# Two experts' remainders in one block of 128 rows, 68 blocks in place of 71

### What is the reference?

```python
def ffn(h, Wr, W1, W2):                      # 4096 tokens of 128, 8 experts of 128 x 512 x 128
    g = softmax(h @ Wr)
    top2_w, top2_idx = top_k(g, 2)
    top2_w = top2_w / sum(top2_w)
    hid = relu(einsum('bsh,ehf->bsef', h, W1))
    expert_out = einsum('bsef,efh->bseh', hid, W2)
    return sum(take_along_axis(expert_out, top2_idx) * top2_w)

x = x + linear_attention(layernorm(x))
x = x + ffn(layernorm(x), Wr, W1, W2)
x = x + delta_memory(layernorm(x))
x = x + ffn(layernorm(x), Wr, W1, W2)
```

### Which lines change?

57 blocks stay whole (`FULL`), as many as there always are. The remainders are cut into at most 21 units of 64 rows; two units, which may belong to two experts, make a block, 11 such blocks in all. A paired block has two entries in the table and two fetches of 64 rows. It takes three weight slots: `W1` of the first unit's expert, `W1` of the second's, and `W2` of the second's; the first unit's `W2` is read in place. Its first product is done in quarters of 64 output rows by 64 columns, its second in halves of 64 output rows. All copies for paired blocks are VectorE's. The table has one more phase, for the units, and the filler rows are stored at the fetches of blocks 41 to 48, waited for ahead of block 57.

```diff
+HALF = P // 2
+FULL = -(-(2 * TOKENS - EXPERTS * (P - 1)) // P)
+UNITS = (2 * TOKENS - FULL * P + EXPERTS * (HALF - 1)) // HALF
+PAIRED = (UNITS + 1) // 2
+BLOCKS, ENTRIES, TAKES = FULL + PAIRED, FULL + 2 * PAIRED, FULL + 3 * PAIRED
-A_FULL, A_TAILS = 40, 31
-B_FULL, B_TAILS = (24, 40), 32
+A_FULL, A_TAILS = 40, 41
+B_FULL, B_TAILS = (24, 40), 41
...
                 elif j == B_FULL[1]:
-                    block_table.tails_stored(sp)
                     wait_apart(sp, block_table.table_ready, 3, K.passed)
                     router.sent_all(sp, (3, 3, 1, 1))
+                elif j == FULL:
+                    block_table.tails_stored(sp)
+                    wait_apart(sp, block_table.table_ready, 4, K.passed)
                 ffn.fetch(sp, j)
...
-                ffn.begun(pool, 36 + (j - 22) * 5 // 7)
+                ffn.begun(pool, 35 + (j - 22) * 5 // 7)
...
     def fetch(self, sp, j):
         b, u = self.slot(j)
+        entries = self.entries(j)
+        n = P // len(entries)
+        rows = [sp.value_load(self.C["table"][0:1, 0, i:i + 1], min_val=0, max_val=UNUSED) for i in entries]
...
+        for half, row in enumerate(rows):
+            sp.dma_start(self.blk[u][half * n:half * n + n, :], self.rows[bass.ds(row, n), :]).then_inc(self.F["blk_in"][u // 2], 16)
...
     def hidden(self, pe, j):
         b = self.first + j
         pe.wait_ge(self.F["blkT_ready"], b + 1)
-        pe.wait_ge(self.F[self.taker(j)], self.takes(j))
+        takes = self.first_weights(j)
+        n = P // len(takes)
+        for i in takes:
+            pe.wait_ge(self.F[self.taker(i)], self.takes(i))
...
         for f in range(FC):
-            ins = pe.matmul(self.hid_bank[j % 2][:, f * P:(f + 1) * P],
-                            self.w1_now[:, b % W1_SLOTS, f * P:(f + 1) * P], self.blkT[:, b % HID_SLOTS, :], start=True, stop=True)
+            for half, i in enumerate(takes):
+                o = half * n
+                for r in range(0, P, n):
+                    c = f * P + r
+                    ins = pe.matmul(self.hid_bank[j % 2][r:r + n, f * P + o:f * P + o + n], self.w1_now[:, i % W1_SLOTS, c:c + n],
+                                    self.blkT[:, b % HID_SLOTS, o:o + n], start=True, stop=True)
         ins.then_inc(self.F["hid_done"], 1)
 
     def output(self, pe, j):
...
+        if n == HALF:
+            second = self.second_weights(j)
+            pe.wait_ge(self.F[self.taker(second)], self.takes(second))
...
         for f in range(FC):
-            ins = pe.matmul(self.y_bank[j % 2][:, 0:P], self.hidT[:, b % HID_SLOTS, f, :],
+            ins = pe.matmul(self.y_bank[j % 2][0:n, 0:P], self.hidT[:, b % HID_SLOTS, f, 0:n],
                             self.C["w2"][:, bass.ds(e, 1), f, :].rearrange("p a c -> p (a c)"),
                             start=(f == 0), stop=(f == FC - 1))
+            if n == HALF:
+                ins = pe.matmul(self.y_bank[j % 2][n:P, 0:P], self.hidT[:, b % HID_SLOTS, f, n:P],
+                                self.w1_now[:, second % W1_SLOTS, f * P:(f + 1) * P], start=(f == 0), stop=(f == FC - 1))
```

More of the change, by code:

```diff
@@ L307, in __init__ @@
         self.upto_all = self.area(EXPERTS + 1, EXPERTS)
+        self.unit_rows = self.area(1, 2 * PAIRED)[:, 0, :]
         self.n_blocks, self.shift, self.ends, self.used, self.capped = (
@@ L345, in part, with bases, count_units, count @@
         filled, regions = self.C["filled"], self.C["regions"]
-        if i == 0:
-            self.count(dve, phase, last, filled, regions)
+        if i == 0 and last:
+            self.count_units(dve, filled, regions)
+        elif i == 0:
+            self.count(dve, phase, filled, regions)
         elif i == 1:
-            self.limits(dve, phase, lo)
+            self.limits(dve, 0 if last else lo)
         elif i == 2:
-            self.experts(dve, lo, hi)
+            self.experts(dve, lo, hi, self.bases(lo, hi, last))
         else:
-            self.starts(dve, phase, lo, hi, last, regions)
-    def count(self, dve, phase, last, filled, regions):
+            self.starts(dve, phase, lo, hi, last, regions, self.bases(lo, hi, last))
+    def bases(self, lo, hi, last):
+        return self.unit_rows[:, 0:hi - lo] if last else self.C["block_rows"][:, lo:hi]
+    def count_units(self, dve, filled, regions):
+        n = (2 * TOKENS - FULL * P) // HALF
+        past = self.past_full[:, 0:n, :]
+        self.then(dve, dve.tensor_scalar(self.unit_rows, self.C["block_rows"][:, 0:2 * PAIRED], 0.5, None, ALU.mult))
+        self.then(dve, dve.tensor_tensor(self.shift, filled[:, :], regions[:, :], ALU.subtract))
+        self.then(dve, dve.tensor_tensor(self.shift, self.shift, self.used, ALU.subtract))
+        self.then(dve, dve.tensor_tensor(past, self.shift.unsqueeze(1).to_broadcast([P, n, EXPERTS]),
+                                         self.unit_rows[:, 0:n].unsqueeze(2).to_broadcast([P, n, EXPERTS]), ALU.is_gt))
+        self.then(dve, dve.tensor_reduce(self.n_blocks, past.rearrange("p b e -> p e b"), AX_X, ALU.add))
+        self.then(dve, dve.tensor_scalar(self.n_blocks, self.n_blocks, float(HALF), None, ALU.mult))
+    def count(self, dve, phase, filled, regions):
         n = TOKENS // P
-        if last:
+        if phase == len(self.bounds) - 2:
             dve.tensor_copy(self.C["tail"][:, :], filled[:, :]).then_inc(self.tail_ready, 1)
-        self.then(dve, dve.scalar_tensor_tensor(out=self.shift, in0=filled[:, :], scalar=0.0 if last else -float(P - 1),
+        self.then(dve, dve.scalar_tensor_tensor(out=self.shift, in0=filled[:, :], scalar=-float(P - 1),
                                                 in1=regions[:, :], op0=ALU.add, op1=ALU.subtract))
@@ L375, in limits, with experts @@
             self.then(dve, dve.tensor_scalar(ends, ends, float(lo * P), None, ALU.add))
-    def experts(self, dve, lo, hi):
+    def experts(self, dve, lo, hi, bases):
         n = hi - lo
         past, inside = self.past_all[:, 0:n, :], self.inside_all[:, 0:n, :]
-        self.then(dve, dve.tensor_tensor(past, self.C["block_rows"][:, lo:hi].unsqueeze(2).to_broadcast([P, n, EXPERTS + 1]),
+        self.then(dve, dve.tensor_tensor(past, bases.unsqueeze(2).to_broadcast([P, n, EXPERTS + 1]),
                                          self.ends.unsqueeze(1).to_broadcast([P, n, EXPERTS + 1]), ALU.is_ge))
@@ L386, in experts, with starts @@
         self.then(dve, dve.tensor_scalar(table, table, float(EXPERTS - 1), None, ALU.min))
-    def starts(self, dve, phase, lo, hi, last, regions):
+    def starts(self, dve, phase, lo, hi, last, regions, bases):
         n = hi - lo
@@ L395, in starts @@
             self.then(dve, dve.tensor_tensor(self.shift, self.shift, self.used, ALU.add))
-        self.then(dve, dve.tensor_tensor(start, self.C["block_rows"][:, lo:hi].unsqueeze(2).to_broadcast([P, n, EXPERTS]),
+        self.then(dve, dve.tensor_tensor(start, bases.unsqueeze(2).to_broadcast([P, n, EXPERTS]),
                                          self.shift.unsqueeze(1).to_broadcast([P, n, EXPERTS]), ALU.add))
@@ L528, in tables @@
         C = self.C
-        for j in range(BLOCKS):
+        for j in range(FULL):
             dve.memset(C["block_rows"][:, j:j + 1], float(P * j))
@@ L742, in linear_attention @@
                  + [phik_flat[:, o + u * DIM:o + (u + 1) * DIM] for u in range(ExpertLayer.BLOCK_SLOTS - wide_y)]}
-        block_table = BlockTable(K, C, "f", rows, rn_flat[:, ExpertLayer.BLOCK_SLOTS * ROW:][:, 0:1280], ((0, A_FULL), (A_FULL, BLOCKS)))
+        block_table = BlockTable(K, C, "f", rows, rn_flat[:, ExpertLayer.BLOCK_SLOTS * ROW:][:, 0:1280], ((0, A_FULL), (A_FULL, FULL), (FULL, ENTRIES)))
         ffn = ExpertLayer(K, C, ctx, "f", 0, rows, parts, homes, wide_bank[0:2], ring, wide_bank[2:4])
@@ L1184, in _ @@
             dve.wait_ge(C["w_in"][0], 32 * EXPERTS)
-            for j in range(W1_AHEAD):
-                ffn.take(dve.tensor_copy, dve, j)
+            for i in range(W1_AHEAD):
+                ffn.take(dve.tensor_copy, dve, i)
             add_output(LAST - 1)
@@ L1190, in _ @@
             for j in range(BLOCKS):
-                if j + W1_AHEAD < BLOCKS:
-                    ffn.take(dve.tensor_copy, dve, j + W1_AHEAD)
+                for i in ffn.takes_beside(j):
+                    ffn.take(dve.tensor_copy, dve, i)
                 if j == 0:
@@ L1213, in _ @@
                     router.placed(dve, LAST)
-                elif 20 <= j < 20 + BlockTable.PARTS:
-                    block_table.part(dve, 1, j - 20)
+                elif 20 <= j < 20 + 2 * BlockTable.PARTS:
+                    block_table.part(dve, 1 + (j - 20) // BlockTable.PARTS, (j - 20) % BlockTable.PARTS)
 class ExpertLayer:
@@ L1234, in __init__, with taker, entries, first_weights @@
         self.shared = n_use == 1
[L1236 to L1242, removed]
+    def taker(self, i):
+        return "w1_copied" if self.shared and i < FULL and i % 2 else "w1_ready"
+    def entries(self, j):
```

(75 more changed lines are left out.)

6 lines of the change are left out of this document (3 added, 3 removed).

### What did one profiled run look like?

One profiled execution on the slowest core, in us unless ns is written; L12 is line 12 of the kernel. 1 busy time (PEld: TensorE's weight loads), 2 busy tenths in 40 slices (PEclk: granted clock), 3 DMA queues, 4 the chain that ended last, 5 costly groups with the idle time before them and its releaser, 6 DMA issues.

```text
span 994.8 us, 31571 instructions
## 1 busy us (share of the span) xinstructions
PE 924.1 (93%) x11919; PEld 691.8 (70%) x11919; DVE 539.6 (54%) x1912; ACT 542.7 (55%) x1082; POOL 366.6 (37%) x387
## 2 busy tenths in 40 slices
PE   7999999999999999968998999999999899998990
PEld 6446655664689999965544684577458589998990
DVE  4236465355476532207579658767786777740104
ACT  2543243325305555536766666785677476675760
POOL 1300412321234776543140102123422337776760
PEclk9999999999999999989999999999999999999995
DMA  8744214403403233225020220120117313232317
GB/s 218 226 88 86 69 46 103 108 22 90 105 26 81 80 93 99 61 58 130 3 87 3 59 74 1 47 88 18 45 31 221 103 40 82 62 103 84 93 39 253
DMA packets 83508, 82.77 MB, mean 83 GB/s; under 512 B 12335, under 2 KB 64388, under 8 KB 82848
## 3 DMA queue, kind: packets, MB, share of 16 engines
q1 hardware_dynamic: 68864, 58.30, 22.2%
q0 software_dynamic: 10176, 19.04, 6.2%
q10 hardware_dynamic: 4320, 3.41, 1.2%
HBM read 53.96 MB, written 27.64 MB: 82 GB/s over the span
## 4 chain that ended last, share of the span: by engine, by line
PE 34%; DVE 7%; ACT 4%; issue 4%; DMA 3%; POOL 2%; SPq 1%; POOLq 0%; DVEq 0%
PE b_ring L1785 8%; PE b_ring L1298 5%; PE b_ring L1309 5%; PE b_ring L1728 4%; PE b_g L1807 4%; PE b_g L1834 3%; ACT early L1962 2%; PE b_ring L1849 2%; DVE b_kq L2204 2%; DMA early<-expert_parts 1%; ACT b_outT L1974 1%; POOL expert_parts L1271 1%; DVE x L1387 1%; DVE b_prod L2113 1%; POOL expert_rows L276 1%
## 5 line engine op out<-in xcount | busy, mean ns | idle before, releaser
L1785 PE MATMUL b_ring<-b_hT,b_qkT 128*128 128x512 f32 x256 | 120.0, 607 | 5.2 <-DVE b_kq L2204 4.6
L2204 DVE SCALAR_TENSOR_TENSOR b_kq<-b_exp,b_ring 128x512 f32<-128x512 f32 x128 | 83.2, 684 | 39.7 <-ACT b_exp L1942 38.1
L276 POOL DMA_INDIRECT expert_rows<-f_route_sent,f_route_place_id x64 | 62.7, 979 | 97.5 <-DVE f_route_place_id L232 50.8
L1942 ACT ACTIVATE b_exp<-b_ring 128x512 f32<-128x512 f32 x128 | 73.7, 604 | 31.0 <-PE b_ring L1785 20.8
L1785 PEld LDWEIGHTS b_ring<-b_hT,b_qkT 128*128 128x128 f32 x256 | 45.4, 189 | 60.6 <-issue 42.2
L977 ACT ACTIVATE phik<-a_ring 128x512 f32<-128x512 f32 x64 | 38.2, 597 | 81.4 <-PE a_ring L820 81.4
L276 POOL DMA_INDIRECT expert_rows<-g_route_sent,g_route_place_id x48 | 51.1, 1065 | 81.0 <-PE b_ring L1849 34.0
L1298 PE MATMUL b_ring<-b_v,b_kq 128*128 128x128 f32 x568 | 75.9, 277 | 0.6 <-issue 0.4
L1309 PE MATMUL b_ring<-wide,b_v 128*128 x568 | 75.8, 277 | 0.0
L1298 PE MATMUL a_ring<-phik 128*128 128x128 f32 x568 | 75.1, 275 | 0.4 <-ACT phik L1319 0.4
L1309 PE MATMUL a_wide<-wide,phiqT 128*128 x568 | 74.7, 275 | 0.0
(11 more groups left out here) (332 smaller groups left out, 1831.8 us busy)
## 6 DMA issues: line engine op xcount, KB each, us to landing
a_rn_wide<-norm_compact SPq DMA_DIRECT2D x28, 512.0 KB, 8.4
wide<-in_L_ffn_W SPq DMA_DIRECT2D x32, 256.0 KB, 5.4
a_rn_wide<-expert_rows SPq DMA_DIRECT2D x71, 65.0 KB
b_coef<-gram_compact SPq DMA_DIRECT2D x4, 1024.0 KB, 4.8
early<-expert_parts SPq DMA_DIRECT2D x16, 256.0 KB, 5.2
b_hT<-expert_rows SPq DMA_DIRECT2D x56, 65.0 KB
x<-in_L_attn_a_x SPq DMA_DIRECT2D x8, 256.0 KB, 4.1
early<-expert_parts SPq DMA_DIRECT2D x4, 512.0 KB, 5.9
```

The source lines that it names most:

```text
L276: pool.indirect_dma_start(self.rows, bass.IndirectOffsetOnAxis(self.place_id[:, k, n:n + 1], 0), self.sent[:, n, k, :], None).then_inc(sel ...
L1785: pe.matmul(ring[n % 4][:, :], w, hT[:, g % 2, half * 512:half * 512 + 512], start=True, stop=True)\
L1942: act.activation(exps[:, n % EXPS, :], ring[n % 4][:, :], ACT.Exp, bias=-1.0).then_inc(S["exp_ready"], 1)
L2204: dve.scalar_tensor_tensor(out=kq[:, p % 2, half:half + FOURS // 2, slot:slot + T * FOUR], in0=exps[:, n % EXPS, :].rearrange("p (a n) -> ...
```

### How long did it take before?

| | |
|---|---|
| median of 3 runs | 997.28 us (994.34 to 997.92) |
| the profiled execution | 996.51 us, its span 994.8 us |
| mean granted clock of TensorE | 0.979 |
| TensorE busy | 924.1 us, 93% |
| VectorE / ScalarE / GpSimd busy | 539.6 / 542.7 / 366.6 us |
| first product of a block (L1298) | 568 instructions in each layer, 277 and 275 ns each |
| second product (L1309) | 568 instructions in each layer, 277 and 275 ns each |

### What was expected?

The prediction took TensorE to be the limit in both expert layers. Dropped blocks -11.3, paired blocks +5.7 and filler stores +1 summed to -4.6 us, hence 992.7 us, range 986 to 1003 us.

### Faster or slower?

The edit cost 1.3% of the run time.

The changed kernel takes 1009.82 us (median of 10 runs, 1006.96 to 1013.04) against 997.11 us of the kernel before (10 runs, 992.64 to 1004.16): ratio 1.0128, 95% interval 1.0104 to 1.0152. It is slower by 12.7 us. The profiled execution has a span of 1008.0 us, 13.2 us over the 994.8 us of before.

A forecast was written before the change was run, and what follows sets the result against it.

The forecast's parts named there:

- TensorE is the limit: Both expert layers: TensorE is busy for 20.00 of 20 us at the full granted clock.
- three blocks fewer give 5.7 us a layer: Both expert layers: a block takes 1.89 us, so three fewer give back 5.7 us each, 11.3 us in all.
- The half tiles overlap: Paired first product: 32 passes of 64 columns at 27 to 34 ns, 0.9 to 1.1 us.
- The way to the other side: Paired first product: half tiles don't overlap, 1.7 us, 16 us over 22 blocks, about 1006 us; slower by over 0.5%: 0.20.
- The 16 passes of a paired second product take 1.0 us: Paired second product: 16 passes on half the array's columns, 62 ns each, 1.0 us in place of about 0.85.
- A paired block takes 2.15 us, 0.26 more than a whole one: Expert layers: estimate with more waits and a register load; 22 paired blocks lose 5.7 us.
- The three weight copies of about 2 us stay just hidden: VectorE, each paired block: three copies of 0.43 us need about 2 us with their issue, just hidden.
- The filler stores cost 1 us, in the second layer: SyncE near block 40: eight stores between fetches, about 2 us a block and store, just over TensorE's pace; 1 us lost.
- The rest of the kernel takes what it took: Outside the expert layers: the final load and sum are as before; no term for the memory layer.

### Why was the prediction wrong?

It forecast 992.7 us, in a range of 986 to 1003; 1009.8 us was measured. The main cause: the 22 paired blocks cost 16.0 us more than as many whole ones, 0.73 us each, where 5.7 us were reckoned, 0.26 each, and that alone is more than the 11.4 us which the six dropped blocks give back. Half of the 0.73 is a register load that TensorE's short passes no longer cover.

- **TensorE is the limit, and three blocks fewer give 5.7 us a layer.** Right: a whole block takes 1.895 us in both kernels.
- **The half tiles overlap, so the 32 passes of a paired first product take about as long as the 8 of a whole one.** Right: the loads take 1.01 us, 31.6 ns each, within the 27 to 34 ns forecast, and without the register load behind it the product takes 0.93 us, where 0.9 to 1.1 was forecast. The way to the other side that was named, passes that do not overlap, did not happen; its price (22 x 0.8 us, which is 17.6 and not the 16 put down) came near the measured time by luck.
- **The 16 passes of a paired second product take 1.0 us.** Right: 1.03 us to the next turn, against 0.89 of a whole one.
- **A paired block takes 2.15 us, 0.26 more than a whole one.** This is the step that failed. It takes 2.49 us with a paired first product alone and 2.52 to 2.68 us with both. The 0.26 was an estimate for everything, and the terms for the two products (0.9 to 1.1 and 1.0 us in place of 0.85 each) use up at least 0.20 of it, so almost nothing was left for the register load and its arithmetic ahead of the second product. The load takes 0.30 us in both kernels. Behind passes of 128 columns, about 110 ns each, it costs nothing or 0.07 us; behind passes of 31 ns the weight loads stand still for 0.24 to 0.28 us as a rule, 0.41 at most. With the load and its arithmetic taken out of the paired blocks (one expert's `W2` always read), a block fell from 2.58 to 2.22 us. Of the other 0.33 us over a whole block, 0.18 are the two products, about as forecast, and 0.15 lies between the turn and the first product, where the passes change from the whole to the half form; that term was missing. That the change of form is the reason is read from where the pauses lie, not tried by itself.
- **The three weight copies of about 2 us stay just hidden.** Mis-sized: with 0.33 us between them they take 2.29 us, and where both products were done in the whole form, blocks that TensorE could do in 1.90 us took 2.2 to 2.7, each first product starting 0.25 us behind a copy. So even with a form that cost nothing, the copies would have taken back 4.3 of the 5.7 us saved in each layer.
- **The filler stores cost 1 us, in the second layer.** Mis-sized, and the place was mostly wrong: the first layer loses 1.96 us, since SyncE has no lead there either after its wait for the last routed rows, and the second 0.6. With the stores moved back alone the kernel took 1004.15 us, ratio 1.009 in place of 1.0128; the intervals overlap, the 2.6 us are read from the traces.
- **The rest of the kernel takes what it took.** The sum has no term for it, and that was wrong: the unchanged memory layer took 5.1 us longer. TensorE's instruction stream is longer ahead of it, and pauses of 0.3 to 2.8 us, whose places lie 256 instructions apart, hit its streams of small matmuls more often: ahead of its gram products, 128 matmuls in 1.48 us for each pair of heads, 7 pauses with 6.8 us, against 2 with 2.6. Shown on the kernel before: 18 tiny matmuls in a time when TensorE waits anyway moved the first pauses to where the changed kernel has them, behind 127, 110 and 93 matmuls, gave 7 pauses with 5.8 us, and the kernel took 7 us more (ratio 1.0071, 1.0041 to 1.01). How much of the 12.7 us is due to it is less sure: with the same places the memory layer took 376.4 us in the kernel before with the 18 matmuls, 376.8 in the changed kernel with its stores moved back and 379.0 in the changed kernel, against 373.9 before, so 2.5 us come in all of them and the rest varies.

In the profiled executions the sum is: paired blocks +16.0, dropped blocks -11.4, filler stores +2.6, memory layer +5.1, the wait for rows about block 40 of the second layer +0.8, which comes without the change too (29.08 us for these twelve blocks in the kernel before with the 18 matmuls, 28.45 without), and +0.1 for the rest, in which differences of up to 1 us cancel; together +13.2 us.

### What carries over to other kernels?

A product cut into small tiles can keep its own pace and still lose, because less time of work is queued behind each instruction: the register load between two products was free behind passes of 110 ns and costs some 0.3 us behind passes of 31 ns. Before packing remainders to save blocks, work out the cost of a packed block on every engine, its copies with their issue too; here the break-even was 0.52 us a block (11.4 / 22), TensorE went over it with 0.73, and the copies alone took up 0.4 of it. And when a change alters the number of a program's instructions, look whether unchanged streams of tiny instructions further on have got longer.

### What did the runs show of the hardware?

TensorE can pause at places that lie a fixed number of instructions apart. In the first pairs of heads the places moved by 36 matmuls when 72 instructions were put ahead, and came back when the instructions ahead were 256 more in all. Not every such place costs time: the kernel before shows a pause in two of the first eight pairs, the changed kernel clearly in three. The pauses seen in the memory layer lie for the most part where instructions are short (128 gram products in 1.48 us, some 11 ns each). In 20 us of whole blocks, 363 instructions of passes some 110 ns apart, TensorE was busy without a break. That the pauses are the fetching of instructions is argued, not shown: the page of the changed kernel has an instruction queue that moved 1.70 MB in 104 pieces, 16.3 KB each.

```profile
q8 instruction: 104, 1.70, 0.7%
```

The Trainium skill's page "Runtime: NRT & Kernel Launch", section "Instruction fetch mechanics", says that instructions are fetched in blocks of 16 KiB, 256 of them, and that crossing a boundary is mostly hidden. The spacing agrees with this trace, and so does the hiding among whole blocks; in the streams of small matmuls some crossings, if they are that, were not hidden and cost 0.3 to 2.8 us.
